# Node stage in three staged steps with added first weights, one reflection and squares on ScalarE; encoder loads four deep

**Trace summary.** The page is one execution under the profiler, slowest core; times in us unless marked ns, Lnnn a source line. Parts: engine busy times, 40 slices in busy tenths (PEclk is TensorE's granted clock), DMA queues, the critical chain, the costliest instruction groups (busy, mean ns, idle before and its releaser), DMA issues. The chain is left out here.

```text
span 6505.9 us, 82830 instructions
## 1 busy us (share of the span) xinstructions
PE 4564.3 (70%) x28079; PEld 3710.7 (57%) x28079; DVE 3935.4 (60%) x10760; ACT 2700.7 (42%) x5827; POOL 2941.3 (45%) x3036
## 2 busy tenths in 40 slices
PE   0541366666666667756666777776778779999996
PEld 0431144444444457756656666665666667888885
DVE  4999533333333358821115888887888886666663
ACT  0010011111111112133335777766777766766764
POOL 1000576767676701000005666656666646555551
PEclk9555555555555578889998999888998989999997
DMA  3001811111111112222224555544554543333331
GB/s 70 1 1 45 70 11 10 10 10 10 10 10 10 10 36 66 72 82 87 85 88 130 153 157 156 155 141 137 152 156 151 156 140 99 100 99 98 99 98 42
DMA packets 439426, 523.62 MB, mean 80 GB/s; under 512 B 201897, under 2 KB 334611, under 8 KB 438803
## 3 DMA queue, kind: packets, MB, share of 16 engines
q1 hardware_dynamic: 331219, 374.11, 19.0%
q0 software_dynamic: 94976, 133.29, 10.6%
q10 hardware_dynamic: 12768, 10.44, 0.5%
HBM read 332.02 MB, written 193.16 MB: 81 GB/s over the span
## 5 line engine op out<-in xcount | busy, mean ns | idle before, releaser
L2639 POOL DMA_INDIRECT l_row<-scratch_xa,fast_rho_i x1176 | 1142.5, 972 | 1556.6 <-POOLq L133 773.4
L2735 ACT ACTIVATE l_norm<-l_pre,l_mean 128x128 f32<-128x128 f32 x2352 | 937.2, 480 | 139.2 <-DVE l_mean L2807 139.2
L2653 PE MATMUL l_psY<-l_hot,l_row 128*128 128x171 f32 (+1 forms) x3528 | 632.8, 333 | 243.0 <-DVE l_hot L2780 163.1
L2657 PE MATMUL l_psY<-l_diag,l_xt 128*128 128x128 f32 x4704 | 651.7, 297 | 211.2 <-DMA l_xt<-scratch_xa 109.2
L2653 PEld LDWEIGHTS l_psY<-l_hot,l_row 128*128 128x128 f32 x3528 | 581.3, 207 | 307.8 <-DVE l_hot L2780 180.8
L2657 PEld LDWEIGHTS l_psY<-l_diag,l_xt 128*128 128x128 f32 x4704 | 615.1, 210 | 247.9 <-issue 230.9
L2639 POOL DMA_INDIRECT l_row<-scratch_xb,fast_rho_i x588 | 588.5, 1001 | 361.9 <-issue 162.6
L2668 PE MATMUL l_psO<-k_w_conv,l_yT 128*128 128x128 f32 x4704 | 701.1, 293 | 0.0
L2120 POOL DMA_INDIRECT g_row<-scratch_rows,fast_src_i x588 | 555.9, 945 | 288.4 <-issue 153.3
L2668 PEld LDWEIGHTS l_psO<-k_w_conv,l_yT 128*128 128x128 f32 x4704 | 588.9, 197 | 143.2 <-issue 143.2
L2791 DVE TENSOR_TENSOR l_pre<-l_psO,l_xt 128x1024 f32<-128x1024 f32 x294 | 358.9, 1221 | 479.3 <-PE l_psO L2668 479.2
(11 more groups left out here) (308 smaller groups left out, 8071.6 us busy)
## 6 DMA issues: line engine op xcount, KB each, us to landing
l_xt<-scratch_xa SPq DMA_DIRECT2D x196, 512.0 KB
scratch_xa<-f_xo SPq DMA_DIRECT2D x98, 512.0 KB
scratch_xb<-l_xo SPq DMA_DIRECT2D x98, 512.0 KB
l_xt<-scratch_xb SPq DMA_DIRECT2D x98, 512.0 KB
scratch_xa<-l_xo SPq DMA_DIRECT2D x98, 512.0 KB
l_row<-scratch_xa,fast_rho_i POOLq DMA_INDIRECT x1176
scratch_rows<-q_row ACTq DMA_DIRECT2D x14, 728.0 KB
j_row<-scratch_rows SPq DMA_DIRECT2D x14, 728.0 KB
```

Source lines behind the costliest of these rows:

```text
L2639: pool.indirect_dma_start(row[h][:, b, :], None, T[old][:, :], bass.IndirectOffsetOnAxis(ap=F["rho_i"][:, s:s + 1], axis=0)).then_inc(rows ...
L2653: t.matmul(y[:, CUT[b]:CUT[b + 1]], row[k % 3][:, b, :], hot[h][:, b, 0:wide_of(b)], start=b % 3 == 0, stop=False, skip_group_check=True)
L2657: last = t.matmul(y[:, s * P:(s + 1) * P], xt[k % 3][:, s, :], diag[h][:, s, :], start=False, stop=s % 4 == 3, skip_group_check=True)
L2735: last = nc.scalar.activation(norm[h][:, s, :], pre[h][:, s, :], ACT.Identity, bias=mn[:, 1, s:s + 1], scale=mn[:, 5, s:s + 1])
```

**Timings so far.**

| what | value |
|---|---|
| time, median of 3 runs | 6518.93 us (6513.4 to 6519.63) |
| the profiled execution's own time | 6507.73 us |
| its span in the trace | 6505.9 us |
| node stage in the trace | about 2345 to 2787 us, 14 groups |
| encoder, in 2780 to 3060 us of the trace | 39 biased outputs of 128x1024 (mean 1225 ns each) |
| encoder's rectification of 128x512 on ScalarE, two in a block | 1162 ns mean |
| 2400 to 2600 us (node stage): busy PE, VectorE, ScalarE | 153.97, 164.64, 40.08 us; granted TensorE clock 0.81 |
| 2850 to 2950 us (encoder): busy PE, VectorE, ScalarE | 63.85, 17.14, 35.03 us; granted TensorE clock 0.90 |

**Computes.**

```python
def reflection(a, b):                       # for a loop edge a == b
    h = relu(concatenate([a, b], axis=1) @ W1.T + b1)      # 2*16 -> 64
    return h @ W2.T + b2                                   # 64 -> 16
def householder(v):
    vn = v / maximum(norm(v), 1e-12)
    return eye(d) - 2.0 * vn[:, None] * vn[None, :]
L_sd = -einsum('eki,ekj->eij', F_s, F_d)    # two reflections in a row
...
x = x + relu(h - scattered messages)
h = maximum(layernorm(x), 0.0)
x1 = relu(h @ W_enc0 + b_enc0) @ W_enc1 + b_enc1           # 16 -> 128 -> 128
```

**Change tried.** In the node stage the two first weights are added once, so that one product takes the place of two. The two reflections by the same v become one step whose factor is 4 (v.x) / |v|^2 (1 - |v|^2 / |v|^2 clipped below at 1e-24). The squares of v and of the centred values, and the last rectification, move from VectorE to ScalarE, placed among its steps of the next groups. The work on VectorE is ordered as finish of group k-2, reflection and variance of group k-1, bias of group k. Rows and x get a third buffer. In the encoder the loaded block gets four buffers in place of two, and its load is issued two places earlier.

```diff
@@ -2290,30 +2290,36 @@
     with ExitStack() as ctx:
         sb = lambda n, s, d: ctx.enter_context(nc.sbuf_tensor("j_" + n, s, d))
         sem = cleared_after(nc, ctx, "j_")
-        xb = [sb(f"x{h}", [P, W, D0], F32) for h in range(2)]
+        xb = [sb(f"x{h}", [P, W, D0], F32) for h in range(3)]
         xo = [sb(f"xo{h}", [P, W, D0], F32) for h in range(2)]
-        row = [sb(f"row{h}", [P, W, TW], F32) for h in range(2)]
+        row = [sb(f"row{h}", [P, W, TW], F32) for h in range(3)]
         feat = [sb(f"feat{h}", [P, W, D0], F32) for h in range(2)]
         rest = [sb(f"rest{h}", [P, W, D0], F32) for h in range(2)]
         hb = [sb(f"h{h}", [P, W, D0], F32) for h in range(2)]
         hT = sb("hT", [P, GG, P], F32)
         hid = [sb(f"hid{q}", [P, SLOTS // 2, P], F32) for q in range(2)]
-        vec = sb("vec", [P, W, D0], F32)
+        w_both = sb("w_both", [P, SLOTS // 2, P], F32)
+        vec = [sb(f"vec{h}", [P, W, D0], F32) for h in range(2)]
+        square = [sb(f"square{h}", [P, W, D0], F32) for h in range(2)]
         prod = sb("prod", [P, W, D0], F32)
         y = sb("y", [P, W, D0], F32)
+        spread2 = [sb(f"spread{h}", [P, W, D0], F32) for h in range(2)]
+        scaled = [sb(f"scaled{h}", [P, W, D0], F32) for h in range(2)]
         centred = [sb(f"centred{h}", [P, W, D0], F32) for h in range(2)]
         inv = sb("inv", [P, W], F32)
         dot = sb("dot", [P, W], F32)
+        less = sb("less", [P, W], F32)
         sums = [sb(f"sums{h}", [P, 4, W], F32) for h in range(2)]
         psT = ctx.enter_context(nc.psum_tensor("j_psT", [P, 8, P], F32))
         psH = [ctx.enter_context(nc.psum_tensor(f"j_psH{q}", [P, SLOTS // 2, P], F32)) for q in range(2)]
         psV = [ctx.enter_context(nc.psum_tensor(f"j_psV{h}", [P, 64, D0], F32)) for h in range(2)]
-        loaded = [sem(f"loaded{h}") for h in range(2)]
+        loaded = [sem(f"loaded{h}") for h in range(3)]
         stored = [sem(f"stored{h}") for h in range(2)]
         packed = sem("packed"); rest_ready = sem("rest_ready")
         step = sem("step"); step2 = sem("step2"); ready = sem("ready"); var_ready = sem("var"); root_ready = sem("root")
         hT_ps = sem("hT_ps"); hT_ready = sem("hT_ready"); hid_ps = sem("hid_ps"); hid_ready = sem("hid_ready")
-        vec_ps = sem("vec_ps"); vec_used = sem("vec_used")
+        vec_ps = sem("vec_ps"); vec_used = sem("vec_used"); both_ready = sem("both_ready"); squared = sem("squared"); vec_done = sem("vec_done")
+        centred_ready = sem("centred_ready"); spread_ready = sem("spread_ready"); scaled_ready = sem("scaled_ready")
         block = ctx.enter_context(nc.Block())
         NB = z.G // 7
         to8 = lambda t: t.rearrange("p (g s) f -> p g (s f)", s=8)
@@ -2322,10 +2328,10 @@
         def _(sp):
             for k in range(NB + 2):
                 if k < NB:
-                    h = k % 2
-                    if k >= 2:
-                        sp.wait_ge(var_ready, k - 1)
-                        sp.wait_ge(rest_ready, k - 1)
+                    h = k % 3
+                    if k >= 3:
+                        sp.wait_ge(centred_ready, k - 2)
+                        sp.wait_ge(rest_ready, k - 2)
                     sp.dma_start(to8(row[h][:, :, :]), blocks7(T["rows"], k, TW)).then_inc(loaded[h], 16)
                     sp.dma_start(to8(xb[h][:, :, :]), blocks7(T["x"], k, D0)).then_inc(loaded[h], 16)
                 if k >= 2:
@@ -2340,16 +2346,17 @@
         def _(pool):
             for k in range(NB):
                 h = k % 2
-                pool.wait_ge(loaded[h], 32 * (k // 2) + 32)
+                pool.wait_ge(loaded[k % 3], 32 * (k // 3) + 32)
                 if k >= 2:
                     pool.wait_ge(hT_ps, k - 1)
-                    pool.wait_ge(var_ready, k - 1)
-                pool.tensor_copy(feat[h][:, :, :], row[h][:, :, 0:D0]).then_inc(packed, 1)
-                pool.tensor_tensor(rest[h][:, :, :], F["acc"][:, k * W:(k + 1) * W, :], row[h][:, :, 0:D0], ALU.add).then_inc(rest_ready, 1)
+                    pool.wait_ge(centred_ready, k - 1)
+                pool.tensor_copy(feat[h][:, :, :], row[k % 3][:, :, 0:D0]).then_inc(packed, 1)
+                pool.tensor_tensor(rest[h][:, :, :], F["acc"][:, k * W:(k + 1) * W, :], row[k % 3][:, :, 0:D0], ALU.add).then_inc(rest_ready, 1)
 
         @block.tensor
         def _(pe):
             t = nc.tensor
+            pe.wait_ge(both_ready, 1)
             for k in range(NB):
                 h = k % 2
                 pe.wait_ge(packed, k + 1)
@@ -2361,14 +2368,14 @@
                 pe.wait_ge(hT_ready, k + 1)
                 if k >= 2:
                     pe.wait_ge(vec_used, k - 1)
+                    pe.wait_ge(squared, k - 1)
                 for g in range(GG + 1):
                     n = k * GG + g
                     if g < GG:
                         if n >= 2:
                             pe.wait_ge(hid_ready, n - 1)
                         for u in range(SLOTS // 2):
-                            t.matmul(psH[n % 2][:, u, :], K["w_self_a"][:, u, :], hT[:, g, :], start=True, stop=False)
-                            last = t.matmul(psH[n % 2][:, u, :], K["w_self_b"][:, u, :], hT[:, g, :], start=False, stop=True)
+                            last = t.matmul(psH[n % 2][:, u, :], w_both[:, u, :], hT[:, g, :], start=True, stop=True)
                         last.then_inc(hid_ps, 1)
                     if g > 0:
                         pe.wait_ge(hid_ready, n)
@@ -2379,23 +2386,51 @@
 
         @block.scalar
         def _(act):
+            def squares(k):
+                act.wait_ge(vec_used, k + 1)
+                if k >= 2:
+                    act.wait_ge(vec_done, k - 1)
+                nc.scalar.activation(square[k % 2][:, :, :], vec[k % 2][:, :, :], ACT.Square).then_inc(squared, 1)
+
+            def squares_centred(k):
+                act.wait_ge(centred_ready, k + 1)
+                if k >= 2:
+                    act.wait_ge(var_ready, k - 1)
+                nc.scalar.activation(spread2[k % 2][:, :, :], centred[k % 2][:, :, :], ACT.Square).then_inc(spread_ready, 1)
+
             def root(k):
                 act.wait_ge(var_ready, k + 1)
                 nc.scalar.activation(sums[k % 2][:, 3, :], sums[k % 2][:, 2, :], ACT.Sqrt, bias=K["eps"][:, 0:1], scale=1.0 / D0).then_inc(root_ready, 1)
-            for k in range(NB):
-                act.wait_ge(hT_ps, k + 1)
-                if k >= 1:
-                    act.wait_ge(hid_ps, k * GG)
-                nc.scalar.activation(hT[:, :, :], psT[:, 0:GG, :], ACT.Copy).then_inc(hT_ready, 1)
+
+            def rectify(k):
+                act.wait_ge(scaled_ready, k + 1)
+                if k >= 2:
+                    act.wait_ge(stored[k % 2], 32 * (k // 2))
+                nc.scalar.activation(hb[k % 2][:, :, :], scaled[k % 2][:, :, :], ACT.Relu).then_inc(ready, 1)
+
+            def serve(n):
+                act.wait_ge(hid_ps, n + 1)
+                if n >= 2:
+                    act.wait_ge(vec_ps, n - 1)
+                nc.scalar.activation(hid[n % 2][:, :, :], psH[n % 2][:, :, :], ACT.Relu, bias=K["b_ref"][:, 0:1]).then_inc(hid_ready, 1)
+
+            for k in range(NB + 2):
+                if k < NB:
+                    act.wait_ge(hT_ps, k + 1)
+                    if k >= 1:
+                        act.wait_ge(hid_ps, k * GG)
+                    nc.scalar.activation(hT[:, :, :], psT[:, 0:GG, :], ACT.Copy).then_inc(hT_ready, 1)
                 for g in range(GG):
-                    n = k * GG + g
-                    act.wait_ge(hid_ps, n + 1)
-                    if n >= 2:
-                        act.wait_ge(vec_ps, n - 1)
-                    nc.scalar.activation(hid[n % 2][:, :, :], psH[n % 2][:, :, :], ACT.Relu, bias=K["b_ref"][:, 0:1]).then_inc(hid_ready, 1)
-                if k >= 1:
-                    root(k - 1)
-            root(NB - 1)
+                    if k < NB:
+                        serve(k * GG + g)
+                    if g == 0 and 1 <= k < NB + 1:
+                        squares(k - 1)
+                    if g == 3 and 1 <= k < NB + 1:
+                        squares_centred(k - 1)
+                    if g == 5 and 1 <= k < NB + 1:
+                        root(k - 1)
+                    if g == 1 and k >= 2:
+                        rectify(k - 2)
 
         @block.vector
         def _(dve):
@@ -2403,50 +2438,63 @@
             st = Steps(dve, step)
             st.begin(0)
             bias = K["b_ref_out"][:, 0:D0]
+            v.tensor_tensor(w_both[:, :, :], K["w_self_a"][:, :, :], K["w_self_b"][:, :, :], ALU.add).then_inc(both_ready, 1)
+
+            def biased(k):
+                h = k % 2
+                dve.wait_ge(vec_ps, k * GG + GG)
+                if k >= 2:
+                    dve.wait_ge(vec_done, k - 1)
+                    dve.wait_ge(squared, k - 1)
```

(74 more changed lines are left out.)

**Estimate beforehand.** The prediction took both stages to be bound by a loop running through a late load. From 6518.9 us it took 75 us for the node stage and 105 us for the encoder, giving 6339 us, range 6285 to 6400.

**After the run.** Change in run time: -3.1%.

The changed kernel takes 6311.53 us (6305.63 to 6320.04, 4 runs) against 6518.17 us before: ratio 0.9685, 95% interval 0.9668 to 0.9702, 206.6 us less. The profiled execution took 6306.09 us.

The account below looks back on a forecast made before the run.

Parts of the forecast that it names:

- an earlier load takes it off the ring: Encoder: with loads early, TensorE's 2.49 us wait goes and the next limit is the loop through the single hidden PSUM.
- The encoder's term: Encoder: about 5.7 us a block against a mean of 6.8, 1.1 x 98 = 105 us won.
- a ring of 5.4 us a block: Encoder: second product 1.8 us, half the first 1.2, two rectifications 2.3, handovers 0.1, through the single hidden PSUM.
- dips of TensorE's clock: Encoder: clock dips raise a block from 5.4 us to about 5.7 us.
- TensorE loses a product, about 6 us of clear time in a group: Node stage: a product of 166.6 us in 784 records over 14 groups goes, about 6 us a group at TensorE's pace.
- Three further terms of the node stage: Node stage: a group from 30.57 to about 24.5 us, 14 x 6.1 = 85 us won, less about 10 us for drain.
- a longer drain: Node stage: the longer drain takes about 10 us off the 85 us won, leaving 75 us.
- The wait behind ScalarE's queue: Node stage: squares ahead of hidden steps five to seven; next vector ends 4 to 5 us late, TensorE idles, restarts slower.
- third buffers and staging take the load off the ring: Node stage: with third buffers and staging, the load no longer stands in the loop that sets a group's time.
- about nine passes off VectorE: Node stage: VectorE loses about nine passes of about 1.09 us, leaving some 17 us of its work in a group.
- The other side: Node stage: TensorE at half clock in series with VectorE, 38 us a group; encoder wins nothing; 6624 us; chance of slower 0.02.

**Why the prediction came out near, and which of its terms missed.**

The forecast was 6339 us, 75 us won in the node stage and 105 us in the encoder. The measured time is 6311.53 us, 206.6 us won; by the traces 47 us came from the node stage and 155 us from the encoder. The total came out near partly by luck: two misses of opposite sign half cancelled.

**The main cause is the encoder's load.** In the kernel before, each block's load stood in SyncE's queue behind the store of an earlier output, and TensorE waited about 2.5 us for it in each block. The forecast said that an earlier load takes it off the ring (the loop of steps, each waiting for the one before, that sets a block's time), and that is what happened: with the encoder's change alone the kernel took 6334.74 us against 6492.25, 157.5 us less, of the 206.6 us of the whole change. It was the order and not the depth: with only two buffers, but the load issued ahead of the store, the kernel had the same ratio to before (0.9668, against 0.9685) and the same pace.

**The encoder's term was mis-sized**, 105 us for 155 (its own product, 1.1 us times 98 blocks, is 108). The forecast added up a ring of 5.4 us a block from the second product, half the first, and two rectifications, and then put 0.3 us on top for dips of TensorE's clock. Measured are 5.21 us without a dip, at a granted clock of 1.00 where it had been 0.90 to 0.93. The two rectifications took 2.11 us back to back, not 2.3. Of the 1.58 us a block (6.79 less 5.21), 1.19 lie between blocks at full clock (6.40 less 5.21); the other 0.39, some 38 us in all, are blocks that had run slower before. The old trace shows that they were slow by the clock: from 2877 to 2958 us its blocks at a granted clock of 1.00 took 6.4 us, those at 0.78 took 7.8 to 7.9. The dips went when the wait went, also with the encoder's change alone (1.00), so taking the wait away paid twice, and the forecast counted the dips as if they stayed. The pace itself could be read beforehand: the last two outputs of the kernel before, whose blocks have no load left to wait for, came 5.20 and 5.21 us after the one ahead.

**In the node stage the failing step is "TensorE loses a product, about 6 us of clear time in a group".** TensorE lost the product, and its steps became slower. With one product in place of two the granted clock in the stage fell from 0.81 to 0.63; with the two products put back into the changed kernel it was 0.94, a group took 23.89 us in place of 26.05, and the ratio to before fell from 0.9685 to 0.9634, some 33 us. The saving was rightly sized for one clock: of the seven steps of a group, one with two products takes 2.68 us at the full clock, one with one product 1.79 us, which makes 6.2 us over the seven. But most steps with one product ran at half clock, at 3.42 us. A saving on an engine was priced at a fixed pace, while its pace depended on the work it had.

**Three further terms of the node stage were off.** The forecast took a group from 30.57 to 24.5 us, 14 times, and then 10 us off for a longer drain. The 30.57 us was one group; the mean over the stage was 29.51, as the first spacing was 21.6 us and two were 28.4; the 24.5 us was not added up from steps, and 26.05 came. The drain did not get longer: from the last biased vector to the encoder's first load it took 26.5 us in place of 32.8. So with the two products put back the node stage wins about 78 us by the traces, close to the 75 that were forecast, but in part because these misses cancel.

**The wait behind ScalarE's queue was foreseen; it is not what keeps the clock low.** The forecast had TensorE stand 4 to 5 us because the squares of the centred values stand ahead of hidden steps, and then restart at the lower clock. The trace shows 4.9 us, and a granted clock of 0.50 behind it. With these squares and the root moved behind the last hidden step the kernel won about 44 us more (ratio 0.9618), a group taking 22.77 us, but the granted clock stayed low, 0.60: the stall cost its own time. The Trainium skill, "TensorE: Matmul & The Clock Gate", section "Part 1: The HAM clock gate", says that the engine's clock is throttled by default and that activity releases the throttle. The trace agrees in that the clock comes back only in the course of work: it was 0.50 behind the wait that ended at 2501.1 us, and 1.00 at 2544 to 2548 us. But from 2512 to 2536 us TensorE was busy without a gap and the granted clock stayed at 0.50 throughout, and there the measurement decides. What about the second product keeps the clock up is left open; no run here takes it apart.

**Load and passes of the node stage.** The forecast let third buffers and staging take the load off the ring. TensorE no longer waits for the load, but not because of the third buffers: with two buffers for rows and x again the ratio was 0.9678, the same. Whether the new order of VectorE's work did it or that VectorE has less of it is not separated by a run. The forecast took about nine passes off VectorE; by the diff seven go, one of them short, and VectorE's busy time in a group fell from 24.4 to 16.1 us, near the 17 that were forecast. That these passes lie on the ring is shown: with the second reflection back the kernel lost about 63 us, 3.85 us a group for about 4 us of VectorE's work.

**The other side**, TensorE at half clock for a whole group and in series with VectorE at 38 us a group, did not come. Half of it was seen: TensorE ran whole groups at a granted clock of 0.50, but beside VectorE and not after it, so that such a group took 26.65 us, about as long as one in which TensorE ran faster and then stood (25.87 us).

**What to carry to other kernels.**

In a queue that holds loads and stores in one order, look first at which store a load stands behind: moving the load ahead by one place was worth as much as four buffers. Look also at the last blocks of a stage, which have nothing left to load: they show its pace without the wait. Before counting a saved product as time, look at the granted clock of the stretch and ask what the engine's remaining work will be granted. Whether blocks at the lower clock go with a wait has to be measured: in the encoder they did (0.90 to 1.00), in the node stage they did not (0.63 to 0.60). On an engine that takes its queue in order, place work that waits for another engine behind the steps that a third engine needs.

**What the runs showed that was not expected.**

Less work on TensorE gave more time: one wide product in place of two lowered the granted clock in the node stage (0.63, against 0.94 with the second product put back), and one of the seven steps of a group went from 2.68 us with two products (at full clock) to 3.42 us with one (at half clock). At that lower level TensorE was busy without a gap in several 4 us stretches one after another, and the clock did not rise. The kernel with two products had a granted clock of 0.94 while TensorE's busy share was 89% (178.85 of 200 us); the kernel with one product and without the stall had 0.60 at a busy share of 93% (186.88 of 200 us). So the higher busy share had the lower clock.
